# A fused MLP, router and selective scan: other slots for the first batch's pieces, and the ssm scaling one slot later

### Which function is being tuned?

```python
def reference(x, ...):                       # x: 8 batches x 256 tokens x 512
    x = x + _layernorm(mlp(_layernorm(x)))   # silu gate, lower half of |gate| dropped, up, down
    x = x + _layernorm(router(_layernorm(x)))# softmax over 64 experts, top 8
    x = x + _layernorm(scan(_layernorm(x)))
    x = x + _layernorm(gated_lora(_layernorm(x)))
    return x

def scan(hidden_states):
    x, z = jnp.split(hidden_states @ in_proj_w, 2, axis=-1)      # 1024 channels each
    xc = silu(conv_b + conv of x over 4 taps)
    ssm_p = jnp.einsum('bdl,ed->ble', xc, x_proj_w)              # 32 + 16 + 16 rows
    dt_r, Bm, Cm = rmsnorm of the three groups of rows, each with its weight
    dt = softplus(dt_r @ dt_proj_w.T + dt_bias)
    h = exp(dt * A) * h + dt * Bm * x                            # over 256 steps, 16 states
    y = (sum over states of h * Cm + D_param * xc) * silu(z)
    return y @ out_proj_w.T
```

### What does the change do?

Two tables change. In PLAN the scaling of the ssm rows (`ssm_apply`) and the first z half-piece go from slot 24 to slot 25, and the last piece of an output tile (`out`, 1) goes from 25 to 24. This holds for all batches. SyncE's sharing of the B and C rows hangs on the same entry. In EARLY the first batch's slots are spread otherwise: "first" of step 15 holds slots 2 to 5 instead of 2 to 11, "second" 6 to 15 instead of 12 to 19, "last" of that step, empty before, holds 16 and 17, and "second" of step 16 holds 18 to 23 instead of 20 to 23.

```diff
-        23: [("out_part", 6)], 24: [("ssm_apply", 0), ("z_first", 0)],
-        25: [("z", 0), ("out", 1), ("y", 5)], 26: [("dt", 8), ("z_first", 1)], 27: [("z", 1)],
+        23: [("out_part", 6)], 24: [("out", 1)],
+        25: [("ssm_apply", 0), ("z_first", 0), ("z", 0), ("y", 5)], 26: [("dt", 8), ("z_first", 1)], 27: [("z", 1)],
...
-    EARLY = {(-1, "last"): range(0, 2), (0, "first"): range(2, 12), (0, "second"): range(12, 20),
-             (1, "second"): range(20, 24), (1, "last"): range(24, 26), (2, "second"): range(26, 28),
-             (2, "last"): range(28, 29)}
+    EARLY = {(-1, "last"): range(0, 2), (0, "first"): range(2, 6), (0, "second"): range(6, 16),
+             (0, "last"): range(16, 18), (1, "second"): range(18, 24), (1, "last"): range(24, 26),
+             (2, "second"): range(26, 28), (2, "last"): range(28, 29)}
```

### What does the profiler show before the change?

One profiled execution on the slowest core, in us unless ns is written; L12 is line 12 of the kernel. 1 busy time (PEld: TensorE's weight loads), 2 busy tenths in 40 slices (PEclk: granted clock), 3 DMA queues, 4 the chain that ended last, 5 costly groups with the idle time before them and its releaser, 6 DMA issues. The chain is left out here.

```text
span 1821.8 us, 21447 instructions
## 1 busy us (share of the span) xinstructions
PE 1663.4 (91%) x6226; PEld 1108.7 (61%) x6226; DVE 1496.9 (82%) x2229; ACT 967.6 (53%) x1986; POOL 890.6 (49%) x692
## 2 busy tenths in 40 slices
PE   8999999999999789999999999999899999674896
PEld 3445454444446468677777687687687677442742
DVE  4778888778874499999998998998998999994545
ACT  3234333333333378677776686785776776551300
POOL 1111211211130377777777777777677777781111
PEclk9999999999999899999999999999999999997989
DMA  8001001000010300301202102103003003003101
GB/s 314 24 12 35 18 19 35 18 18 17 24 34 7 139 29 1 117 1 49 80 1 94 36 1 94 35 1 129 1 1 128 1 1 116 1 1 108 57 29 64
DMA packets 40004, 85.96 MB, mean 47 GB/s; under 512 B 8336, under 2 KB 9616, under 8 KB 39888
## 3 DMA queue, kind: packets, MB, share of 16 engines
q1 hardware_dynamic: 39888, 84.60, 13.3%
HBM read 71.75 MB, written 12.85 MB: 46 GB/s over the span
## 5 line engine op out<-in xcount | busy, mean ns | idle before, releaser
L1104 POOL TENSOR_TENSOR c_state<-c_dtx,c_B_all 128x1024 f32<-128x1024 f32 x256 | 601.7, 2355 | 129.6 <-PE c_y L1381 127.4
L1294 DVE TENSOR_TENSOR_SCAN c_decay<-c_decay,c_state 128x1024 f32<-128x1024 f32 x256 | 586.3, 2290 | 26.0 <-DVE c_x_res L1359 6.0
L1381 PE MATMUL c_y<-c_state,c_ident 128*128 128x256 f32 x2048 | 497.8, 387 | 55.9 <-DVE c_state L1296 54.5
L1177 ACT ACTIVATE c_decay<-c_dt,c_A_neg 128x256 f32<-128x256 f32 x1024 | 426.7, 464 | 215.3 <-DVE c_state L1296 206.9
L1381 PEld LDWEIGHTS c_y<-c_state,c_ident 128*128 128x128 f32 x2048 | 390.0, 193 | 148.1 <-DVE c_state L1296 63.5
L1296 DVE TENSOR_TENSOR c_state<-c_decay,c_C_all 128x1024 f32<-128x1024 f32 x256 | 313.4, 1224 | 8.8
L1413 PE MATMUL c_front<-c_xnT,c_in_proj 128*128 128x256 f32 x992 | 240.8, 388 | 3.8 <-ACT c_z L1236 2.9
L1413 PEld LDWEIGHTS c_front<-c_xnT,c_in_proj 128*128 128x128 f32 x992 | 185.3, 191 | 47.4 <-issue 15.8
L690 PE MATMUL a_down_bank<-a_w_down,a_actT 128*128 128x512 f32 x352 | 161.6, 608 | 4.5 <-ACT a_actT L601 4.5
L648 PE MATMUL a_mm<-a_w_gate,a_xnT 128*128 128x512 f32 (+1 forms) x384 | 153.4, 556 | 2.4 <-ACT a_xnT L548 1.4
L648 PE MATMUL a_mm<-a_w_up,a_xnT 128*128 128x512 f32 (+1 forms) x384 | 155.1, 554 | 0.0
(11 more groups left out here) (250 smaller groups left out, 1845.6 us busy)
## 6 DMA issues: line engine op xcount, KB each, us to landing
c_B_all<-bc_rows SPq DMA_DIRECT2D x32, 512.0 KB, 7.6
c_C_all<-bc_rows SPq DMA_DIRECT2D x32, 512.0 KB, 8.7
a_x_in<-x SPq DMA_DIRECT2D x16, 256.0 KB, 2.7
c_in_proj<-in_proj SPq DMA_DIRECT2D x2, 2048.0 KB, 16.3
a_x_res<-x SPq DMA_DIRECT2D x16, 256.0 KB, 2.6
x_after_router<-a_x_out SPq DMA_DIRECT2D x16, 256.0 KB, 2.1
c_x_in<-x_after_router SPq DMA_DIRECT2D x8, 512.0 KB, 3.9
c_x_res<-x_after_router SPq DMA_DIRECT2D x8, 512.0 KB, 3.7
```

The lines of the kernel that those rows point to most:

```text
L1104: X.tensor_tensor(state[:, g, :].rearrange("p (n l) -> p n l", n=GN), a, B_all[:, parity, g * GN:(g + 1) * GN, :], ALU.mult).then_inc(inpu ...
L1177: last = A.activation(decay[g % 2][:, n, :], dt[:, j % 2, :], ACT.Exp, scale=A_neg[:, j, g * GN + n:g * GN + n + 1])
L1294: V.tensor_tensor_scan(hidden, hidden, state[:, g, :], 0.0, ALU.mult, ALU.add).then_inc(scanned, 1)
L1381: last = T_.matmul(y_bank[j % 2][:, 0:L], ident[:], state[:, g, n * L:(n + 1) * L], start=(g == 0 and n == 0), stop=(g == G - 1 and n == G ...
```

### What were the times without the change?

| | before |
|---|---|
| median of 3 runs | 1821.7 us (1818.99 to 1824.93) |
| profiled execution, its own time | 1823.58 us |
| span in the profile | 1821.8 us |
| TensorE matmul busy | 1663.4 us, 91% |
| VectorE busy | 1496.9 us, 82% |
| ScalarE busy | 967.6 us, 53% |
| GpSimd busy | 890.6 us, 49% |
| mean granted TensorE clock | 0.971 |

### What was expected?

The prediction took VectorE to set the pace in the scan and a chain between engines to bound the MLP's end. It summed 1821.7 + 7 - 8 = 1820.7 and predicted 1820.5 us, range 1811 to 1829.

### Faster or slower?

Change in run time: +0.27%.

| | before | after |
|---|---|---|
| median of 12 runs each | 1822.8 us | 1827.7 us |
| ratio, 95% interval | | 1.0027 [1.0019, 1.0036] |
| span in the profile | 1821.8 us | 1827.9 us |
| first scan of the selective scan starts | 633.0 us | 642.3 us |
| last scan starts | 1647.5 us | 1651.5 us |

The change costs 4.8 us. The pair of profiles differs by 6.1 us: 9.2 are lost before the first scan, 5.25 come back between the first and the last, and 2.1 lie behind the last scan. That last part is not put down to the change: over the eight traces of this study it takes 171.3 to 176.4 us, and 171.6 us in one that has both new tables. Starts compare to about 2 us only: the first convolution stands at 552.75 in the kernel before and at 550.86 in a kernel whose code up to there is the same. Lengths do not suffer from that.

The account below looks back on a forecast made before the run.

Parts of the forecast that it names:

- The start of the down projection: End of the MLP steps, TensorE: the down projection starts at about 580.5 instead of 582, so little is won.
- the logits of tile 14: End of the MLP steps, behind the down projection: two slots come back (3.7 us), so these logits end 2 us late.
- The cost up to the ssm projection: End of the MLP: ssm projection from 601.46 to about 607.5, plus 6 us, plus 2 if the clock drops; estimate plus 7.
- The wait for the root: Scan, VectorE: its wait of 20.9 us in seven batches for the root behind ssm goes with the scaling one slot later.
- The gain in the scan: Scan, seven batches: 1.0 us a batch, perhaps 0.3 more from the earlier output piece; entered as minus 8 us.
- The rival named for slower: Scan: TensorE, lagging VectorE by over a slot, takes up the gain; MLP cost remains, 1829 us; slower had chance 0.24.

### Why the forecast missed

The forecast was no change, 1820.5 us in 1811 to 1829, as a cost of 7 us at the end of the MLP against a gain of 8 us in the scan. Measured are 1827.7 against 1822.8 us: slower by 0.27% (0.19 to 0.36%), so clearly slower. That the time lies in the range is owed to the range's width, 8.5 us upward, and not to the account. Cost and gain were both there; the cost was put too low, and the gain too high because a limit in the scan was left out of the sum.

**The main cause of the loss** is that ScalarE makes two copies too late. The new spread puts slot 6, and with it the copy of the first x piece (a part of the input projection) that the first convolution reads, behind the exponentials of tile 13, the router's softmax, which wait for logits from other engines; slot 18, with the last x piece, stands behind those of tile 14. The first convolution starts at 560.2 instead of 552.8 us, and the last one, which used to be done ahead of the down projection, at 601.9. With only these two copies put one part of a step earlier, and every other engine's order as in the change, the kernel took 1816.9 us, 0.52% or 9.5 us less than the change; the first scan of the selective scan started at 631.2 instead of 642.3. With the new spread alone the loss was 6.6 us (ratio 1.0036), with the later scaling alone the gain 5.6 us (0.9969).

**The start of the down projection: right, by two misses that cancel in part.** It was forecast at 580.5 and came at 581.2 (582.0 before), although an x piece and a convolution (slots 16 to 19) had left TensorE's stretch ahead of it. The late first convolution takes the place of that work. That convolution was forecast 8.3 us later and came 7.5 us later, but took 5.37 us where the kernel before has 3.70. With slots 6 to 11 left in their old place, ahead of those exponentials, the down projection started at 572.4. That the logits of tile 14 come 2 us late was right too (598.0 before, 600.1 after).

**The cost up to the ssm projection: the term that was mis-sized.** It was put at 6 us, with 2 more as a possibility for the clock, and entered as 7. The ssm projection (TensorE's product that gives the ssm rows) was forecast at 607.5 and came at 610.9, 9.5 us later than before, and the first scan 9.2. Of the 3.4 us between forecast and measurement the last convolution has 3.0: it was entered with the 3.69 us that it took in the trace before, and behind idle stretches of TensorE it took 6.68. The granted clock was 0.57 in the mean from 602 to 609 us, a mixture of the two levels of 1.2 and 2.4 GHz, and 1.00 in the same stretch with the two copies moved, where the last convolution took 3.67 us. So idle stretches of TensorE can cost themselves and then part of the work behind them. Not each of them does: the wait of 2.31 us ahead of the ssm projection stands in both kernels, and the projection took 5.33 us in the changed one and 3.64 with the copies moved. The Trainium skill, "TensorE: Matmul & The Clock Gate", section "What's actually happening", has the lower level as the state after idling and the full one after sustained work; the trace agrees, with 6.68 against 3.67 us for the same 16 matmuls.

With TensorE's waits filled by products that nobody reads, both convolutions took 3.62 us and the ssm projection 3.64. The filling was too long and the kernel no faster (1828.8 us, ratio 1.0036), but of the 7.5 us by which it delayed the first convolution only 2.2 were left at the first scan. How the loss divides is read from the kernel with the two copies moved: of 11.1 us at the first scan 6.4 are lengths of the last convolution, the ssm projection and the z piece behind it, the rest earlier starts. Of these lengths only the 3.0 of the convolution are new in the change; the kernel before had its ssm projection (5.57) and that z piece (5.41) long as well. The long first convolution is no part of the 11.1: it took 5.40 us with the copies moved too.

**The wait for the root: right.** The scaling of the ssm rows on VectorE waited for a root that ScalarE makes, 20.9 us in seven batches. That wait went to zero, and the next slot waits 2.3 us for its decay instead. Its scan starts 1.75 us earlier (5.84 instead of 7.59 us behind the scan of the slot before it), where 1.78 were worked out from the decay's end.

**The gain in the scan: mis-sized too, by a limit that was left out.** 8 us were entered, from 1.0 a batch (7.0 in seven batches) and perhaps 0.3 more for the earlier output piece (9.1). From the first to the last scan the trace shows 1014.5 us before and 1009.2 after, 5.3 less. The later scaling alone gave 5.6 us in the timed runs, and 2.1 in its own trace (1012.4 us). What is missing lies in one instruction of a single column, the shift that the output's layer norm applies to the second output tile. It takes 0.15 to 0.16 us everywhere before; after, it takes 1.34 to 1.36 in six batches. VectorE reaches it about 1.5 us earlier in the batch and meets a product of GpSimd there, at whose end it ends:

```profile
881.47 1.36 DVE L1348 SCALAR_TENSOR_TENSOR c_out_stats<-c_out_stats 128x1 f32<-128x1 f32 x1
...
880.46 2.36 POOL L1104 TENSOR_TENSOR c_state<-c_dtx,c_B_all 128x1024 f32<-128x1024 f32 x1
```

That is 1.2 us more in place of a wait of 0.28, 0.9 us a batch in six batches, 5.5 in all. The product ahead of this one waits 2.8 us for TensorE's sum over states, and the change does not bring it forward. Here are the scan of slot 24 and that product, before and after, and the scan behind the shift before (after, it starts at 883.14):

```profile
847.85 2.29 DVE L1294 TENSOR_TENSOR_SCAN c_decay<-c_decay,c_state 128x1024 f32<-128x1024 f32 x1
...
868.17 2.35 POOL L1104 TENSOR_TENSOR c_state<-c_dtx,c_B_all 128x1024 f32<-128x1024 f32 x1 [2.82 <-PE c_y L1381]
...
876.08 2.30 DVE L1294 TENSOR_TENSOR_SCAN c_decay<-c_decay,c_state 128x1024 f32<-128x1024 f32 x1 [0.31 <-DVE c_out_stats L1348]
```

```profile
855.49 2.29 DVE L1294 TENSOR_TENSOR_SCAN c_decay<-c_decay,c_state 128x1024 f32<-128x1024 f32 x1
...
875.80 2.37 POOL L1104 TENSOR_TENSOR c_state<-c_dtx,c_B_all 128x1024 f32<-128x1024 f32 x1 [2.83 <-PE c_y L1381]
```

The product starts 20.3 us behind the scan of slot 24 in both kernels, in all six batches. The scan behind the shift starts 28.2 us behind it before and 27.6 after: of the 1.75 us won at slot 25 about 0.6 are left. Six such batches and 1.6 us in the first of the seven, which has no such shift, make 5.1 of the 5.3 us.

With GpSimd's root for that shift put back to its old slot the shift took 0.16 us again and VectorE waited 1.7 us for the root instead; the scan behind it was back at 28.2 us, and the kernel took 1830.3 us (ratio 1.0047). So the long shift is shown, and that this placing does not win its time back; whether another would was not tried. The Trainium skill, "SBUF — State Buffer", section "Who interferes with whom", says that a VectorE instruction with two SBUF inputs contends with a GpSimd instruction that reads SBUF, and by that page's section "Summary: rules for kernel authors" the second of the two to issue is blocked until the first has finished. The trace agrees: the shift, with both inputs in SBUF, ends at 882.83, the product at 882.82; the scan, with one input in PSUM, is 2.29 to 2.30 us long whatever GpSimd does.

**The rival named for slower**, that TensorE, which lags VectorE in the scan, takes up all of the gain there and leaves 1829 us, came near in time. In cause it was right in part: GpSimd's product behind TensorE's sum keeps its place in the batch and takes 0.9 us a batch, but about two thirds of the forecast gain stood (5.3 of 8 us by the pair of traces).

### What carries over to other kernels?

When pieces of work are moved between the places of a software pipeline, follow the piece on every engine: here TensorE's share moved within its own queue, while ScalarE's share of the same slot jumped over a wait of another chain. Price the work behind a new idle stretch of TensorE at the lower clock as well, by rows of the kernel that stand behind such a stretch: here 16 matmuls took 3.6 to 3.7 us at full clock and up to 6.7 us behind idling. Where VectorE is to get ahead of GpSimd, look at its smallest instructions: one column can take as long as what is left of GpSimd's product. And before a gain is multiplied by the number of batches, look for the next instruction in the batch that another engine times: here 1.75 us won in one slot were 0.6 us five slots later.

### What did the hardware show beyond that?

- A 128x1 VectorE instruction on two SBUF operands took 0.16 or up to 1.36 us, and its length, not an idle row, held the wait: in the changed kernel the groups of VectorE's busy time hide 7.1 us of waiting between 645 and 1640 us. The busy time of VectorE rose from 1496.9 to 1502.8 us with the same work.
- The length of the scan varied from trace to trace: 1009.2 to 1012.4 us over the six traces with the later scaling, 1013.9 and 1014.5 without. Part of it is the same thing: the shifts of both norms, one and two columns wide, took 18.4 us in the changed kernel (1009.2 us) and 20.6 with the later scaling alone (1012.4 us).
- A 128x128 float32 product was issued as two matmul instructions (68 for 34), and at a granted clock of 1.00 the 34 took 7.81 us.
